# A recommendation tower on one core: the last group's gram ahead of its layers, whole-block stores, and a rearranged opening

## The edit

In the end: the last tile's transposes and gram come right after layer 1 of the group before; layer 2 of that group follows the gram, then the layers of the last group's first tile, and layer 3 of the group before. The last gram gets an SBUF buffer of its own. The first tile's pack is split over two queues with a semaphore for each part. In all groups a tile's gram is stored by four DMAs of whole 26 x 26 blocks, where eight stored little more than the upper triangle. In the opening: the weight splits are spread among the copies of the first group, and 22 matmuls whose results nobody reads stand behind the transposes of its second tile.

```diff
-                for j in range(PACK):
-                    for f, n in STORES:
-                        sp.dma_start(scratch[q % 2, f:f + n, f:PAIR_G, b * TILE + j * GMM:b * TILE + (j + 1) * GMM],
-                                     gram[f * PACK + j:(f + n - 1) * PACK + j + 1:PACK, j, f:PAIR_G, :])\
-                            .then_inc(gram_stored[b], 16)
+                for j in range(PACK):
+                    sp.dma_start(*stored_block(q, b, j)).then_inc(gram_stored[b], 16)
...
+            def stored_block(q, b, j):
+                return scratch[q % 2, :, :, b * TILE + j * GMM:b * TILE + (j + 1) * GMM], gram[j:GRAM_M:PACK, j, :, :]
...
             store_gram(LAST, 0)
-            pack_x1(LAST, 1)
+            sp.wait_ge(x1_high_made, LAST)
+            sp.wait_ge(x1_low_made, LAST)
+            sp.wait_ge(gram_stored[0], 16 * PACK * GROUPS)
+            for kt in range(PAIR_KT - 1):
+                for move in KT_BLOCKS[kt]:
+                    sp.dma_start(*packed_block(LAST, tile_cols(0), *move)).then_inc(last_x1_packed[0][kt], 16)
...
+            pool.wait_ge(gram_stored[0], 16 * PACK * GROUPS)
+            for move in KT_BLOCKS[PAIR_KT - 1]:
+                pool.dma_start(*packed_block(LAST, tile_cols(0), *move)).then_inc(last_x1_packed[0][PAIR_KT - 1], 16)
...
+            def keep_busy(n):
+                pe.wait_ge(gram_copied, CHUNKS)
+                for _ in range(n):
+                    nc.tensor.matmul(ps_g[1][:, 0:SLOTS, :].rearrange("p k n -> p (k n)"), ident_r[:, :], ids_cast[:, :],
+                                     start=True, stop=True)
...
                     if 2 + m < T_BATCHES:
                         transpose_batch(q, 1, 2 + m)
+                        if q == 0:
+                            keep_busy((4, 12, 6)[m])
...
             for m in range(M1):
                 layer1(LAST - 1, m)
-                if m == 1:
-                    transpose_batch(LAST, 1, 2)
-            layer2(LAST - 1)
-            transpose_batch(LAST, 1, 3)
-            layer3(LAST - 1)
-
-            pe.wait_ge(last_weights_loaded, 32)
-            pe.wait_ge(dense_loaded, 16 * GROUPS)
-            pe.wait_ge(x1_packed, 16 * N_MOVES * GROUPS)
-            pe.wait_ge(y_copied, LAST)
-            for bank in range(2):
-                pe.wait_ge(bank_copied[bank], bank_uses(bank, N_TILES * T_BATCHES - 1))
-            last_layer1(0, [PAIR_KT] + list(range(PAIR_KT)))
-            pe.wait_ge(last_h1_odd, M1)
-            transpose_batch(LAST, 1, 4)
+                if 2 + m < T_BATCHES:
+                    transpose_batch(LAST, 1, 2 + m)
             features_ready(LAST, 1)
             for c in range(CHUNKS):
                 last_gram_chunk(c)
+            layer2(LAST - 1)
+            pe.wait_ge(last_weights_loaded, 32)
+            pe.wait_ge(dense_loaded, 16 * GROUPS)
+            pe.wait_ge(h2_copied, M2 * LAST)
+            last_layer1(0, [PAIR_KT] + list(range(PAIR_KT)))
             pe.wait_ge(last_gram_copied[0], CHUNKS)
             pe.wait_ge(last_gram_copied[1], CHUNKS)
+            layer3(LAST - 1, last_y)
             last_layer2(0)
             last_layer1(1, [PAIR_KT])
             last_layer3(0)
...
@@ vector, group 0 @@
+                else:
+                    split_weights(0)
...
                 copy_transposes(q, 0)
                 if q > 0:
                     split_x1(q - 1)
+                else:
+                    split_weights(1)
+                    split_weights(2)
                 copy_transposes(q, 1)
-                if q == 0:
-                    split_weights(0)
                 for m in range(M1):
                     if q > 0:
                         split_h1(q - 1, m)
                     if 2 + m < T_BATCHES:
                         copy_transposes(q, 2 + m)
-                    if q == 0:
-                        split_weights(m + 1)
+                    if q == 0 and m == 0:
+                        split_weights(3)
                 if q == 0:
-                    split_weights(M1 + 1)
+                    split_weights(4)
+                    split_weights(5)
...
@@ scalar @@
+                    if q == 0 and i == N_ONEHOT - 1:
+                        split_weights(0)
+                        split_weights(1)
                     if i % 2 == 1 or i == N_ONEHOT - 1:
                         copy_products(q, i // 2)
...
                     copy_gram(q, 0, c)
+                    if q == 0 and c == 0:
+                        split_weights(2)
...
-            relu1(LAST - 1)
-            relu2(LAST - 1)
-            copy_scores(LAST - 1)
+            relu1(LAST - 1, range(2))
...
                 nc.scalar.activation(last_features(f, n).rearrange("d f (m j) -> d f m j", j=PACK), features(f, n, 1),
                                      ACT.Copy).then_inc(last_features_made, 1)
+            relu1(LAST - 1, range(2, M1))
```

More of the change, by code:

```diff
@@ L74 @@
 N_MOVES = len(BLOCKS)
-STORES = [(0, 12), (12, PAIR_G - 12)]
-N_STORES = PACK * len(STORES)
 def block_size(f):
@@ L144, in build @@
         gram = gram_all[:, :].rearrange("p (j g k) -> p j g k", j=PACK, g=PAIR_G)
-        last_gram = gram_all[0:PAIR_G, :].rearrange("f (g s) -> f g s", g=PAIR_G)
         with ExitStack() as ctx2:
@@ L150, in build @@
             feat_last = under("feat_last", [128, TILE, ROWS])
+            last_gram = under("last_gram", [PAIR_G, PAIR_G, TILE])
         table_high = sb("table_high", [OH_PARTS, N_ONEHOT, OH_ROWS * DIM], fp32r)
@@ L218, in build @@
         last_weights_loaded = sem("last_weights_loaded")
-        last_x1_packed = [sem(f"last_x1_packed{kt}") for kt in range(PAIR_KT)]
+        last_x1_packed = [[sem(f"last_x1_packed{b}_{kt}") for kt in range(PAIR_KT)] for b in range(SLOTS)]
         last_h1_made = sem("last_h1_made")
@@ L263, in last_gram_copy, with packed_block @@
             return last_gram[:, :, at:at + CHUNK], src.rearrange("f k g -> f g k")
+        def stored_block(q, b, j):
+            return scratch[q % 2, :, :, b * TILE + j * GMM:b * TILE + (j + 1) * GMM], gram[j:GRAM_M:PACK, j, :, :]
+        def packed_block(q, cols, f, kt, row):
+            n, g = block_size(f)
+            return x1[row:row + n * g, kt, cols], scratch[q % 2, f:f + n, f:PAIR_G, cols]
         def last_block(f, kt, row):
@@ L271, in h_bank @@
             return ps_m[m % 2][:, 0:GCOLS]
-        last_h1_banks = [ps[:, 0:TILE] for ps in ps_m + ps_t]
+        last_h1_banks = [ps[:, 0:TILE] for ps in ps_t + ps_m]
         last_h2_banks = [ps_g[1][:, m * CHUNK // 2, :] for m in range(M2)]
-        last_y = ps_g[0][:, 0, 0:SLOTS]
+        last_y = ps_g[0][:, 0, 0:2 * SLOTS]
         table_banks = [ps_g[1][0:OH_PARTS, h * CHUNK // 2:(h + 1) * CHUNK // 2, :].rearrange("p k n -> p (k n)")
@@ L307, in store_gram, with pack_x1 @@
                 for j in range(PACK):
-                    for f, n in STORES:
-                        sp.dma_start(scratch[q % 2, f:f + n, f:PAIR_G, b * TILE + j * GMM:b * TILE + (j + 1) * GMM],
-                                     gram[f * PACK + j:(f + n - 1) * PACK + j + 1:PACK, j, f:PAIR_G, :])\
-                            .then_inc(gram_stored[b], 16)
-            def pack_x1(q, tiles):
+                    sp.dma_start(*stored_block(q, b, j)).then_inc(gram_stored[b], 16)
+            def pack_x1(q):
                 if q > 0:
@@ L317, in pack_x1 @@
                     sp.wait_ge(x1_low_made, q)
[L318 to L324, removed]
+                for b in range(SLOTS):
+                    sp.wait_ge(gram_stored[b], 16 * PACK * (q + 1))
+                for move in BLOCKS:
+                    sp.dma_start(*packed_block(q, slice(0, GCOLS), *move)).then_inc(x1_packed, 16)
             def load_dense(q):
@@ L336, in _ @@
                 store_gram(q, 1)
-                pack_x1(q, SLOTS)
+                pack_x1(q)
             sp.wait_ge(onehot_used, HALVES * GROUPS)
@@ L347, in _ @@
             for move in KT_BLOCKS[0]:
-                sp.dma_start(*last_block(*move)).then_inc(last_x1_packed[0], 16)
-            sp.wait_ge(y_copied, GROUPS)
+                sp.dma_start(*last_block(*move)).then_inc(last_x1_packed[1][0], 16)
+            sp.wait_ge(y_copied, LAST)
             sp.dma_start(out_v, y[:, :]).then_inc(out_stored, 16)
@@ L381, in _ @@
             for move in KT_BLOCKS[2]:
-                pool.dma_start(*last_block(*move)).then_inc(last_x1_packed[2], 16)
+                pool.dma_start(*last_block(*move)).then_inc(last_x1_packed[1][2], 16)
         @block.tensor
@@ L510, in layer2, with layer3 @@
                     products(m, [M1 - 1]).then_inc(h2_made, 1)
-            def layer3(u):
+            def layer3(u, scores):
                 pe.wait_ge(h2_copied, M2 * (u + 1))
@@ L517, in layer3 @@
                     for kt in range(M2):
-                        last = nc.tensor.matmul(ps_y[:, b:b + 1], h2[:, kt, tile_cols(b)], w3_sb[:, kt:kt + 1],
```

(94 more changed lines are left out.)

## What the kernel has to compute

```python
e = jnp.stack([tbl_0[ids[:, 0]], ..., tbl_25[ids[:, 25]]], axis=1)      # 2048 x 26 x 128
combined = jnp.concatenate([dense[:, None, :], e], axis=1)              # 2048 x 27 x 128
interactions = jnp.einsum('bfd,bgd->bfg', combined, combined)
z = interactions[:, iu, ju]                                             # upper triangle, 351
h = jnp.concatenate([z, dense], axis=1)                                 # 479
h = jnp.maximum(h @ W_top1 + b_top1, 0.0)                               # 512
h = jnp.maximum(h @ W_top2 + b_top2, 0.0)                               # 256
y = h @ W_top3
```

## The kernel as it stood

| | |
|---|---|
| time, median of 3 (390.42 to 395.36) | 394.92 us |
| the profiled execution's own time | 393.65 us |
| its span | 391.8 us |
| TensorE matmuls busy | 360.8 us (92%) |
| VectorE busy | 226.2 us (58%) |
| ScalarE busy | 155.3 us (40%) |
| GpSimd busy | 261.4 us (67%) |
| chain that ended last | PE 70%, POOL 16%, issue 6%, DMA 4% |

### One profiled run, no edit

One profiled execution on the slowest core, in us unless ns is written; L12 is line 12 of the kernel. 1 busy time (PEld: TensorE's weight loads), 2 busy tenths in 40 slices (PEclk: granted clock), 3 DMA queues, 4 the chain that ended last, 5 costly groups with the idle time before them and its releaser, 6 DMA issues.

```text
span 391.8 us, 7670 instructions
## 1 busy us (share of the span) xinstructions
PE 360.8 (92%) x3184; PEld 354.8 (91%) x3184; DVE 226.2 (58%) x199; ACT 155.3 (40%) x266; POOL 261.4 (67%) x282
## 2 busy tenths in 40 slices
PE   1987889998999999999999999999999999993967
PEld 0876789998999999999999999999999999993857
DVE  5997289623991469434981489245953399241310
ACT  3876663342433442343334243344334333423111
POOL 5777777777777777777777777777777777710010
PEclk9999969999999999999999999999999999996997
DMA  8994243314232323223331423233332323620010
GB/s 203 246 280 127 59 90 82 95 47 95 66 95 70 68 75 89 86 62 84 71 102 55 90 60 84 86 71 78 78 92 58 92 68 93 219 53 20 2 20 1
DMA packets 50126, 34.39 MB, mean 88 GB/s; under 512 B 38009, under 2 KB 43574, under 8 KB 50093
## 3 DMA queue, kind: packets, MB, share of 16 engines
q1 hardware_dynamic: 40262, 15.68, 17.2%
q0 software_dynamic: 8864, 17.91, 16.3%
q10 hardware_dynamic: 967, 0.33, 0.4%
HBM read 29.79 MB, written 3.91 MB: 86 GB/s over the span
## 4 chain that ended last, share of the span: by engine, by line
PE 70%; POOL 16%; issue 6%; DMA 4%; SPq 3%; DVE 1%; ACT 0%
PE ps_g L410 26%; PE ps_g L453 18%; POOL emb L372 16%; PE ps_t L428 6%; PE ps_m L472 4%; PE ps_m L474 4%; PE ps_m L473 4%; PE ps_g L467 2%; PE ps_m L389 2%; SPq L309 2%; PE ps_m L529 1%; SPq L323 1%; DMA x<-gram 1%; PE ps_m L518 1%; PE ps_t L529 1%
## 5 line engine op out<-in xcount | busy, mean ns | idle before, releaser
L372 POOL DMA_INDIRECT emb<-in_tbl_dram,ids_all x272 | 258.7, 951 | 84.8 <-issue 80.8
L644 DVE TENSOR_TENSOR onehot<-ps_m,row_id 128x2048 fp32r<-128x2048 f32 x72 | 159.9, 2281 | 22.1 <-PE ps_m L389 22.1
L410 PE MATMUL ps_g<-onehot,table_high 125*128 125x256 f32 x576 | 142.9, 289 | 6.4 <-DVE table_low L703 3.2
L410 PE MATMUL ps_g<-onehot,table_low 125*128 125x256 f32 x576 | 138.6, 281 | 0.0
L410 PEld LDWEIGHTS ps_g<-onehot,table_high 125*128 125x128 f32 x576 | 110.3, 191 | 8.0 <-issue 6.7
L410 PEld LDWEIGHTS ps_g<-onehot,table_low 125*128 125x128 f32 x576 | 110.4, 192 | 0.0
L453 PE MATMUL ps_g<-featT 128*104 128x104 f32 x960 | 94.8, 258 | 1.9 <-DVE featT L655 1.6
L453 PEld LDWEIGHTS ps_g<-featT 128*104 128x104 f32 x960 | 93.1, 175 | 2.5 <-DVE featT L655 1.8
L815 ACT ACTIVATE gram<-ps_g 104x832 f32<-104x832 f32 x60 | 51.8, 863 | 47.6 <-PE ps_g L453 46.2
L786 ACT ACTIVATE featT<-ps_g 128x512 f32<-128x512 f32 (+1 forms) x40 | 22.1, 554 | 68.6 <-PE ps_g L410 62.5
L655 DVE COPY featT<-ps_t 128x512 f32<-128x512 f32 (+1 forms) x35 | 21.2, 605 | 45.3 <-PE ps_t L428 45.3
(11 more groups left out here) (58 smaller groups left out, 309.0 us busy)
## 6 DMA issues: line engine op xcount, KB each, us to landing
emb<-in_tbl_dram,ids_all POOLq DMA_INDIRECT x272, 2.5
table_raw<-in_tbl_dram SPq DMA_DIRECT2D x9, 448.0 KB
gram_dram<-gram SPq DMA_DIRECT2D x60, 39.0 KB
gram_dram<-gram SPq DMA_DIRECT2D x60, 24.5 KB
w_raw<-in_W_top_dram SPq DMA_DIRECT2D x1, 1024.0 KB, 20.6
w_last<-in_W_top_dram SPq DMA_DIRECT2D x1, 1024.0 KB, 5.5
x<-in_dense_t_dram SPq DMA_DIRECT2D x7, 128.0 KB, 2.4
x<-gram_dram SPq DMA_DIRECT2D x7, 78.0 KB
```

The source lines that it names most:

```text
L372: pool.indirect_dma_start(out=emb[:, slot, k, :], out_offset=None, in_=tables[GATHERED_TABLES[f]][:, :], in_offset=bass.IndirectOffsetOnAx ...
L410: last = nc.tensor.matmul(onehot_rows(q, i, 1), part[:, i, r * DIM:(r + 1) * DIM], onehot[0:OH_PARTS, half % ONEHOT_BUFS, k, :], start=(r ...
L644: nc.vector.tensor_tensor(onehot[:, half % ONEHOT_BUFS, :, :], ps_m[i % 2][:, 0:GCOLS].unsqueeze(1).to_broadcast(shape), rows.unsqueeze(2) ...
```

## Measured

The edit saved 3.7% of the run time.

The kernel after takes 378.79 us (median of 4 runs, 378.64 to 379.12), the kernel before 394.14 us in the same job (390.42 to 395.36). The ratio is 0.9627, with a 95% interval of 0.956 to 0.9694: 15.35 us less. In the later jobs the kernel before had medians of 392.39 and 392.41 us, so by those the change is worth 13.6 us.

A forecast was written before the change was run, and what follows sets the result against it. TensorE was taken to bound the end, waiting for rows through DMA and computing at a low clock, while GpSimd's gathers pace the body. 394.9 - 13 (end) - 2.5 (opening) gives 379.4 us, range 374.5 to 386.

The forecast's parts named there:

- The end, forecast 13 us: After the last group's gram starts: running the last gram earlier fills TensorE's waits; 14.9 us less two deductions gives 13.
- 1.6 + 2.8 = 4.4 on the clock: Last group's first tile layers (5.2 us for about 3.6) and last pass (5.5 us, 2.8 too many) run at low clock.
- 10.5 for the waits: In the end: TensorE's idle times of 5.8, 1.0, 0.9 and 2.8 us, for packed rows and around the last gram.
- two deductions of about 1 us: Taken off the end's 14.9 us: about 1 for a wait for h2, 1 for delays by moved copies.
- a new wait for h2: In the reordered end: TensorE would newly wait for h2, costing about 1 us.
- delays by moved copies: In the reordered end: the copies that were moved would cause delays of 1 us.
- a bubble ahead of the last gram: In the old end: 1.3 us of bubble before the last gram, entered in the sum as 1.0.
- The opening, forecast 2.5 us: In the opening: splits moved forward and unread products give back about 3.5 us, of which 2.5 are counted.
- GpSimd's unbroken line of gathers: 272 gathers without a pause end near 345.1, so the last transposes can't come much sooner; 2.5 us counted.
- The strongest way to slower: Whole-block stores in every tile lengthen each of 272 gathers by 0.08 us: 22 us more, near 401 us; slower 0.03.
- The total: Whole kernel: 394.9 less 13 for the end and 2.5 for the opening gives 379.4 us.

## Afterwards

### Why the prediction was right, with one step that was not

The kernel became 15.35 us faster in its first job and 13.6 by the medians of the later ones; 15.5 us were forecast. The main cause is the new order of the end. With it alone, with the old opening and the old stores, the kernel took 378.75 us against 392.39 before. TensorE used to wait 5.84 us for the packed rows of the last group's first tile and 1.48 us for those of the second; the last gram now runs in that time, and the traces show 39.6 us behind the gram of the last group's first tile where 54.3 stood.

**The end, forecast 13 us: right, a little low.** The traces give 14.75 us behind the first tile's gram, the times 13.6. Two parts were told apart. Unread products (matmuls whose results nobody reads) put into the waits of the old order raised the clock behind them and took 4.4 us off (388.04 against 392.41); the forecast had put 1.6 + 2.8 = 4.4 on the clock. That leaves 9.2 us of the 13.6 for the waits themselves. The rows agree: behind the gram of the last group's first tile the waits of TensorE named in the traces, the one ahead of the very last products aside, add up to 10.4 us before (5.84, 0.39, 0.51, 0.90, 1.30 and 1.48) and 1.4 us after (0.59 and 0.79), 9.0 less. With 4.5 us for the clock that is 13.5 of the trace's 14.75; the last 1.2 us are in pieces that the rows don't single out. The forecast had 10.5 for the waits, less two deductions of about 1 us, so 8.5. The first deduction, a new wait for h2 (what layer 2 hands to layer 3), is 0.79 us. The second, delays by moved copies, went with a bubble ahead of the last gram that was counted as wholly gone: of its 0.90 us of waiting, 0.59 are still there. So the bubble and this deduction together gave 0.3 us, where the forecast had 1.0 less 1, nothing.

TensorE in the old end stood idle for 5.84 us, and the granted clock was 0.64 in that window and 0.68 in the next, with the work that followed; in the window of the last pass, behind waits of 1.30 and 1.48 us, it was 0.53, near the lower of the two levels of 1.2 and 2.4 GHz. The Trainium skill, "TensorE: Matmul & The Clock Gate", "What's actually happening", tells of two states of the array's clock gate, which are these two levels, the lower one by default and after idleness. The trace of the kernel after agrees as far as it goes: its longest wait in the end is 0.79 us, and the granted clock is 1.00 over its span.

**The opening, forecast 2.5 us: this step failed.** The change moved weight splits out of the way of copies and put 22 unread products behind transposes of the first group; 3.5 us were to be won there and 2.5 of them kept to the end. None that can be measured were kept. The first half held: the opening's second gram starts 1.5 us sooner, runs at clock 1.00 instead of 0.70 and takes 7.1 us (49.53 to 56.63) instead of 8.8, so that TensorE is 3.25 us ahead at 82 us, against 3.5 forecast. But with the old opening put back the kernel took 378.84 us against 378.79. The forecast looked at the right bound, GpSimd's unbroken line of gathers, at the wrong place. It asked whether the last transposes wait for the last rows; they don't, as in the kernel after GpSimd is done with the last gather at 345.99 and the last transpose runs at 348.35 without a wait. The rows are late in the second group, at 85 to 90 us, where TensorE waits 3.27 us with the new opening. With the old one it waits 1.00 us in the kernel before and 1.22 with the new end, and hardly in the trace of the kernel with the old opening and the old stores, whose awaited rows were there by 89.01. With the old opening TensorE is ready for these rows at 89.51 in the trace of before, and at the median landing time of 2.5 us they come at about 89.1 (an estimate), so it already ran within 0.4 us of the gathers, and a lead won ahead of this place comes to rest at it. With 4 of 272 gathers left out ahead of that point the same two openings differ by 2.6 us (374.73 against 377.34): the gain is real, and gathers held it back.

**Why the lead is not won back.** In the body both engines advance by the same 42.7 us a group. Two successive grams of first tiles stand 42.74 us apart before (252.00 and 294.74), and 42.74 us apart as well with four gathers left out and the new opening (247.50 and 290.24), so this is TensorE's own pace there. GpSimd's 34 gathers take 34 x 1.249 = 42.5 us, but from the third group to the seventh one gather in each lasts 1.1 to 1.3 us in place of 0.94:

```profile
257.12 1.25 POOL L372 DMA_INDIRECT emb<-in_tbl_dram,ids_all  x1 [0.30 <-issue]
...
258.34 0.69 DVE L655 COPY featT<-ps_t 128x512 f32<-128x512 f32 x1 [0.79 <-PE ps_t L428]
```

The gather ends at 258.37, when VectorE starts its copy of the transposes behind the gram (258.34). What holds it was not tried. So the distance between the engines stays as it is: from the end of GpSimd's work on the last gather of the second tile's fourth batch to the batch's transposes it is 2.97 us in the second group and 3.01 to 3.04 in the next five before, 1.69 and then 1.77 to 1.90 after. Rows hardly come late again, and TensorE has no idle time left in which a lead could be made up.

**The strongest way to slower did not come.** A third more store packets were feared to lengthen the gathers by 0.08 us each. The mean gather went from 951 to 954 ns, 0.003 us, and with the eight stores put back, on top of the old opening, the time moved from 378.84 to 378.75 us. Four whole blocks or eight triangles make the same time here; the stores are no part of the gain.

**The total.** 379.4 was forecast and 378.79 measured, so the total is that close by luck, as two errors of opposite sign met: the opening was over-counted by 2.5 us, and the 13 us of the end fall 2.3 us short of the first job's difference of 15.35 us. Of these 2.3 us, 1.7 are that the kernel before had a median of 394.14 us in that job and 392.4 in the later ones.

### What to carry to other kernels

When one engine makes what another uses, and both go at the same pace, a lead won by the user lasts only until it next meets the maker. Look in the trace for the first place behind the gain where the two come close, a wait however short or rows that land just in time, and count the gain as lost there unless the other engine is moved too. At the end of a kernel, where data goes through DMA between dependent stages, look for independent work that can run in the meantime; it pays twice, once for the wait and once for the clock behind it. Unread products in a wait give back the clock alone, here a third of it.

### What was not expected of the hardware

How long a gather takes to land varies by more than GpSimd's work on it does. Take the 67th gather, the last of those that TensorE needs near 90 us (three tiles of 17, and four batches of four). From the start of GpSimd's work to the landing it took 3.86 us in the kernel before, 4.08 with the new end and the old opening, 3.30 with unread products in the old end, and 2.59 in the kernel after; with the old opening and the old stores it was used 2.57 us behind that start, without a wait.

In the two slowest cases the stores of a gram began to be issued 0.1 us behind the start of that gather (86.72 and 86.60; 86.95 and 86.84), and in the kernel after those stores had all been issued before it started (83.47 to 86.92, gather at 87.10). But in the case without a wait eight stores began 0.1 us ahead of the gather (86.33 and 86.44) and it was quick all the same. So stores in flight alone don't make it late. Whether the exact order of the two matters was not tried, and the cause stays open.
